# Attention kernel: the 16 block moves of a group staggered over the slabs 0, 2, 1, 3

**Profiler page.** One profiled execution on the slowest core, in us unless ns is written; L12 is line 12 of the kernel. 1 busy time (PEld: TensorE's weight loads), 2 busy tenths in 40 slices (PEclk: granted clock), 3 DMA queues, 4 the chain that ended last, 5 costly groups with the idle time before them and its releaser, 6 DMA issues.

```text
span 913.4 us, 14716 instructions
## 1 busy us (share of the span) xinstructions
PE 830.5 (91%) x3789; PEld 675.6 (74%) x3789; DVE 805.6 (88%) x908; ACT 692.3 (76%) x1005; POOL 690.5 (76%) x325
## 2 busy tenths in 40 slices
PE   1057999999999999999999999999999999999985
PEld 1045888887887888777888878888778788887873
DVE  7979889998989999988999989999889999999971
ACT  1058788887888888878888788888778888887861
POOL 0005888888888888887888788888788888888884
PEclk9999999999999999999999999999999999999997
DMA  9927788887898888888978878889888888898883
GB/s 339 409 90 177 167 227 227 217 226 198 229 247 221 216 228 217 214 211 218 247 224 213 227 200 225 208 230 245 230 210 221 213 223 211 223 238 232 208 224 110
DMA packets 82683, 201.94 MB, mean 221 GB/s; under 512 B 28912, under 2 KB 29424, under 8 KB 82672
## 3 DMA queue, kind: packets, MB, share of 16 engines
q1 hardware_dynamic: 54336, 153.16, 63.6%
q10 hardware_dynamic: 28336, 48.64, 18.3%
HBM read 50.60 MB, written 16.91 MB: 74 GB/s over the span
## 4 chain that ended last, share of the span: by engine, by line
PE 38%; DVE 20%; issue 13%; DMA 11%; SPq 11%; POOL 3%; ACT 3%; DVEq 1%; ACTq 1%; POOLq 0%
PE value_sums L634 15%; SPq L192 10%; DMA pt_raw<-turned 9%; DVE turned L495 7%; DVE neg_max L484 7%; PE scores L611 6%; PE scores L612 5%; PE scores L613 5%; POOL pt_low L245 3%; DVE stats L442 2%; PE projected L596 2%; PE projected L589 2%; DVE value_sums L508 2%; PE projected L590 1%; PE projected L591 1%
## 5 line engine op out<-in xcount | busy, mean ns | idle before, releaser
L245 POOL TENSOR_TENSOR pt_low<-pt_raw,pt_high 128x1024 fp32r<-128x1024 f32 x256 | 614.3, 2403 | 146.2 <-ACT pt_high L340 122.6
L495 DVE STREAM_TRANSPOSE turned<-probs 128x1024 f32<-128x1024 f32 x256 | 315.5, 1233 | 40.9 <-DMA pt_raw<-turned 38.7
L347 ACT ACTIVATE probs<-scores,neg_max 128x1024 f32<-128x1024 f32 x256 | 285.8, 1116 | 72.7 <-DVE neg_max L484 71.0
L340 ACT CAST pt_high<-pt_raw 128x1024 fp32r<-128x1024 f32 x256 | 267.6, 1045 | 88.1 <-DMA pt_raw<-turned 62.4
L484 DVE TENSOR_REDUCE neg_max<-scores 128x1 f32<-128x1024 f32 x256 | 308.6, 1205 | 20.3 <-PE scores L613 20.3
L611 PE MATMUL scores<-u_high,y_high 128*128 128x512 f32 x512 | 208.7, 408 | 14.0 <-DVE y_low L474 7.2
L612 PE MATMUL scores<-u_low,y_high 128*128 128x512 f32 x512 | 200.9, 392 | 0.0
L613 PE MATMUL scores<-u_high,y_low 128*128 128x512 f32 x512 | 200.5, 392 | 0.0
L634 PE MATMUL value_sums<-pt_high,v_high 128*128 128x512 f32 x512 | 140.6, 399 | 9.0 <-ACT pt_high L340 9.0
L634 PE MATMUL value_sums<-pt_low,v_high 128*128 128x512 f32 x512 | 136.6, 390 | 0.0
L634 PE MATMUL value_sums<-pt_high,v_low 128*128 128x512 f32 x512 | 136.5, 389 | 0.0
(11 more groups left out here) (61 smaller groups left out, 510.0 us busy)
## 6 DMA issues: line engine op xcount, KB each, us to landing
pt_raw<-turned SPq DMA_DIRECT2D x1024, 128.0 KB, 3.0
turned<-in_x SPq DMA_DIRECT2D x32, 512.0 KB, 8.8
inv_rows<-inverses ACTq DMA_DIRECT2D x64, 256.0 KB, 3.8
out_dram<-x_in ACTq DMA_DIRECT2D x32, 512.0 KB, 5.0
x_in<-in_x ACTq DMA_DIRECT2D x28, 512.0 KB, 4.7
x_in<-in_x SPq DMA_DIRECT2D x4, 512.0 KB, 6.8
inverses<-inv_sum ACTq DMA_DIRECT2D x64, 2.0 KB, 2.2
w_in<-in_w_kqv ACTq DMA_DIRECT2D x1, 192.0 KB, 4.3
```

The costliest lines, as they stand in the source:

```text
L245: nc.gpsimd.tensor_tensor(slab(pt_low[:, buf, a]), pt_raw[:, a, :], slab(pt_high[:, buf, a]).bitcast(F32), ALU.subtract).then_inc(pt_low_r ...
L340: nc.scalar.copy(pt_high[:, buf, a].rearrange("p m i -> p (m i)"), pt_raw[:, a, :]).then_inc(pt_high_ready, 1)
L347: nc.scalar.activation(probs[:, j % PROBS, :], scores[j % 2][:, :], ACT.Exp, bias=neg_max[:, s:s + 1], scale=1.0, accum_out=row_sum[:, s:s ...
L495: nc.vector.transpose(turned[:, buf, :, :, t, :].rearrange("p q m i -> p m q i"), probs[:, j % PROBS, :].rearrange("p (m q j) -> p m q j", ...
```

**Timings so far.**

| what | value |
|---|---|
| median of 3 runs | 922.97 us |
| profiled execution | 915.28 us |
| its span | 913.4 us |
| TensorE matmul | 830.5 us busy, 91% |
| VectorE | 805.6 us busy, 88% |
| ScalarE | 692.3 us busy, 76% |
| GpSimd | 690.5 us busy, 76% |
| moves (queue q1, with the x loads of SP) | 63.6% of 16 engines' span |
| queue q10 (ScalarE's) | 18.3% of 16 engines' span |
| mean traffic of all transfers | 221 GB/s |

**Task.**

```python
# x is (32, 128, 32, 32): 32 batches, 128 channels, 1024 tokens
mean = jnp.mean(x, axis=(0, 2, 3), keepdims=True)
var = jnp.var(x, axis=(0, 2, 3), keepdims=True)
t = (x - mean) * jax.lax.rsqrt(var + EPS)
t = t * gamma[None, :, None, None] + beta[None, :, None, None]
t = t.reshape(B, C, H * W).transpose(0, 2, 1)
q, k, v = jnp.split(t @ W_kqv.T + b_kqv, 3, axis=-1)
s = jnp.einsum('bnc,bmc->bnm', q, k) / scale          # scale = sqrt(128)
attn = jax.nn.softmax(s, axis=-1)
o = jnp.einsum('bnm,bmc->bnc', attn, v)
o = o @ W_proj.T + b_proj
return o.transpose(0, 2, 1).reshape(B, C, H, W) + x
```

**Modification.** The slabs are taken in the order 0, 2, 1, 3 by SP, ScalarE and GpSimd. The moves of neighbouring slabs in that order are interleaved by the table `STAGGER`, whose entries are (place of the slab in the order, which of its four moves); `TARGETS` gives the quarter that each move writes. The slabs read by successive moves are thus 0 0 0 2 0 2 1 2 1 2 1 3 1 3 3 3, where they were 0 0 0 0 1 1 1 1 2 2 2 2 3 3 3 3. The last move of the four slabs in turn stands at place 5, 10, 13 and 16 of the queue, where it was at 4, 8, 12 and 16; the first, with its wait for GpSimd, stands at 1, 4, 7 and 12, where it was at 1, 5, 9 and 13. Number, size and bytes of the moves are as they were.

```diff
@@ -28,6 +28,10 @@
 STORE_LAG, RELOAD_LAG = OUT_LAG + 1, OUT_LAG + 3
 BLOCK = 32
 BLOCKS = P // BLOCK
+SLABS = (0, 2, 1, 3)
+STAGGER = ((0, 0), (0, 1), (0, 2), (1, 0), (0, 3), (1, 1), (2, 0), (1, 2), (2, 1), (1, 3), (2, 2), (3, 0), (2, 3), (3, 1),
+           (3, 2), (3, 3))
+TARGETS = ((0, 2, 1, 3), (2, 0, 3, 1), (1, 3, 0, 2), (3, 1, 2, 0))
 CENTRE_STEPS, HIGH_STEP, LOW_STEP = (1, 2), 3, 3
 V_STEPS, V_HIGH_STEPS, V_LOW_STEPS = (3, 4), (4, 5), (4, 5)
 Y_STEPS, Y_HIGH_STEPS, Y_LOW_STEPS = (5, 6), (6, 7), (6, 2)
@@ -179,23 +183,19 @@
                              x_v[:, bass.ds(2 * pair + parity, 1), :].rearrange("p b t -> p (b t)"),
                              ).then_inc(x_ready[parity], 16)
 
-            def move(group, buf, a):
-
-                if a == 0:
-
-                    sp.wait_ge(turned_ready, (group + 1) * GROUP)
-                    sp.sem_inc(sp_waits)
-
-                after(sp, pt_low_ready, (group - 1) * BLOCKS + a + 1 if not isinstance(group, int) or group else 0)
-
-                for q in (0, 2, 1, 3):
+            def moves(group, buf):
+
+                sp.wait_ge(turned_ready, (group + 1) * GROUP)
+                sp.sem_inc(sp_waits)
+                for n, nth in STAGGER:
+                    if nth == 0:
+
+                        after(sp, pt_low_ready, (group - 1) * BLOCKS + n + 1 if not isinstance(group, int) or group else 0)
+
+                    a, q = SLABS[n], TARGETS[n][nth]
                     sp.dma_start(pt_raw[q * BLOCK:(q + 1) * BLOCK, a, :],
                                  turned[a * BLOCK:(a + 1) * BLOCK, buf, q].rearrange("p m t i -> p (m t i)"),
                                  ).then_inc(moved[a], 16)
-
-            def moves(group, buf):
-                for a in range(BLOCKS):
-                    move(group, buf, a)
 
             for rnd in range(STAT_ROUNDS):
                 for k in range(STAT_SLOTS):
@@ -235,12 +235,13 @@
                 nc.gpsimd.tensor_tensor(u_low[:, buf, s], u[:, buf, s], u_high[:, buf, s].bitcast(F32),
                                         ALU.subtract).then_inc(u_low_ready, 1)
 
-            def slab_low_part(group, buf, a):
-                if a == 0:
+            def slab_low_part(group, buf, n):
+                a = SLABS[n]
+                if n == 0:
 
                     after(pool, value_sums_ready, group - 1)
 
-                pool.wait_ge(pt_high_ready, group * BLOCKS + (a + 1))
+                pool.wait_ge(pt_high_ready, group * BLOCKS + (n + 1))
                 slab = lambda t: t.rearrange("p m i -> p (m i)")
                 nc.gpsimd.tensor_tensor(slab(pt_low[:, buf, a]), pt_raw[:, a, :], slab(pt_high[:, buf, a]).bitcast(F32),
                                         ALU.subtract).then_inc(pt_low_ready, 1)
@@ -331,8 +332,9 @@
                     s = slice((k - BANKS) * BANK, (k - BANKS + 1) * BANK)
                     nc.scalar.copy(v_high[:, buf, s], bank[:, :]).then_inc(proj_high, 1)
 
-            def slab_high_part(group, buf, a):
-                if a == 0:
+            def slab_high_part(group, buf, n):
+                a = SLABS[n]
+                if n == 0:
 
                     after(act, highs_used, group - 1)
 
```

**After the run.** New time over old: 1.0149, so slower.

The changed kernel takes 934.61 us, the median of 10 runs (927.15 to 938.30), against 920.75 us for the kernel before, also 10 runs. The ratio of the mean times is 1.0149 with a 95% interval of 1.0115 to 1.0183: it is slower, by some 14 us. Two runs of the kernel before, of 963.54 and 2951 us, are not part of the ratio.

The account below looks back on a forecast made before the run. The exchange moves, limited by the half read, were taken to hold up VectorE, with TensorE and the maximum, exponential and transpose chain binding right behind. Two thirds of VectorE's 38.7 us wait gained: 923 - 25 = 898 us, range 880 to 920.

Parts of the forecast that it names:

- The half of the partitions that is read limits the moves: Exchange of blocks between partitions: eight moves in succession read each half, taken as the limit; alternating the source should help.
- The time of an issue, 0.592 us, is held up by the transfers and can go toward 0.507 us: Queue of the moves: issue going from 0.592 toward its minimum of 0.507 us ends a group's 16 moves 1.4 us sooner.
- the expected gain of 1.4 us a group: Group's 16 moves: faster issues end them 1.4 us sooner, as long as VectorE's mean wait of 1.38 us.
- The exchange runs with little to spare: Steady part: 128 KB per 0.59 us, 221 GB/s, taken as the traffic's rate, with the transfer engines 83% busy.
- The opening loads moved 409 GB/s at the same busy digit: Opening loads from DRAM into all partitions: 409 GB/s, so the engines are slow later for a reason other than their count.
- VectorE's wait for the moves, 38.7 us, is on the path: VectorE before overwriting the turned buffer: 38.7 us in 28 waits, two thirds, 25 us, counted as gained.
- The writes already alternate: Exchange moves: writes already alternate between partition halves, so the source half was taken to be the limit.
- The strongest way to the other side: Queue of the moves: rate doesn't rise, queue blocks on slabs GpSimd still reads, about 930 us; slower had chance 0.09.
- The late slab part: Stagger in the queue: first two slabs end later, at the 5th and 10th move instead of the 4th and 8th.

**Why the prediction was wrong.**

**The main cause.** The change was forecast at 898 us and took 934.6 us. What costs most of the time is the order in which the changed kernel writes: before, successive moves wrote the lower and the upper half of the partitions in strict turn, and the new table of quarters breaks that turn in 5 places of each group's 16 moves. With only this done to the kernel before (all slabs, places, reads and waits as they were, the sequence of written halves taken from the changed kernel) it took 1.0131 times as long (1.0102 to 1.0160); the change itself took 1.0149 times (1.0115 to 1.0183). With 8 such places, from the plain order 0, 1, 2, 3 of the quarters, it took 1.0177 times (1.0131 to 1.0223).

**How it reaches the end.** The same 54336 packets of the moves' queue used 607 us of each engine's time instead of 581 us, both in the changed kernel and in that experiment. In the experiment the 16th move of an even group (all of VectorE's waits for moves stand before transposes of even groups) is issued 10.94 us after the first, as before (10.96 us), but the last slab lands at 16.02 us instead of 15.44 us, and VectorE, which may overwrite the transposed tiles of two groups before only then, waits 57.9 us in all instead of 38.7 us. Over all groups from 10 to 57 the 16th issue of the experiment is likewise where it was, 10.25 against 10.24 us. In the changed kernel VectorE's wait is 54.5 us.

**A second, smaller cause overlaps it.** The change also puts the second slab's last move at place 10 of the queue instead of 8, and ScalarE, which takes the slabs in order between its exponentials, waits for it. With that, the third slab begun one place earlier, and the writes strictly in turn, the kernel took 1.0086 times as long (1.0059 to 1.0112), ScalarE's wait before the second slab going from 15.9 to 44.5 us. It is 40.0 us in the changed kernel. The two don't add up: 1.0131 and 1.0086 would give 1.022 and the change measures 1.015. Where both were weakened (the second slab's end back at place 8 and 3 breaks instead of 5, by starting the third slab at place 9) the loss was gone, 1.0011 (0.9978 to 1.0045), and ScalarE's wait before the second slab was 1.4 us, though it still waited 103.0 us in all. Where only the breaks were cut to 3 it was 1.0094 (1.0059 to 1.0128).

**Step by step.**

- *The half of the partitions that is read limits the moves.* This is the step that failed first. With the stagger kept and the slabs in the order 0, 1, 2, 3, so that the half that is read changes 5 times in a group instead of 11, the kernel took 1.0165 times as long (1.0102 to 1.0227), which can't be told from the change's 1.0149. An effect of the reads under some 0.9% could hide there, but not the 2.7% that was forecast. By themselves, 16 moves took 12.1 us reading one half and 11.7 us reading both in turn, with packets of 0.286 and 0.289 us. The half that is read showed only between the moves of two queues: there 32 moves took 23.2 us all reading the lower half and 19.7 us reading opposite halves. The Trainium skill, "SBUF — State Buffer", section "Door 1: The DMA port swizzle (why `[64,N]` ≈ `[32,N]`)", says that partitions 0 to 63 sit on 8 of 16 ports and 64 to 127 on the other 8; the 23.2 and 19.7 us, and the 14.2 us for moves over all 128 partitions, agree with that. The section "Can I just issue two DMAs to hit both halves?" of the same page of the Trainium skill puts two concurrent transfers, one on each half, at only 6% over a single one. The 15% between 19.7 and 23.2 us is another comparison, of two queues with two, and no run here repeats the page's.
- *The time of an issue, 0.592 us, is held up by the transfers and can go toward 0.507 us.* Wrong. With nothing else running an issue still took 590 ns. The records give 0.507 us for the move that opens a group, which stands behind a wait, 0.52 us for the one that opens a slab, and 0.59 us for one issued right behind another, with 0.04 us between them. The minimum was another case of the same instruction, not a faster rate. In these runs one queue therefore starts such a move every 0.63 us (128 KB in 0.63 us is 208 GB/s), whatever it reads; the expected gain of 1.4 us a group had no source. One issue is really held up: the eighth of an even group takes 2.03 us on average in the kernel before (0.62 us in odd groups). In the changed kernel it takes 0.77 us, right after a stop of 1.15 us before the seventh, so nothing was gained there; what holds it isn't shown.
- *The exchange runs with little to spare: 128 KB in 0.59 us is 221 GB/s, and the traffic of the steady stretch stands at that rate.* The two numbers agree by chance. The 220 GB/s are of all transfers; the queue of the moves carried 153.16 MB in 913.4 us, 168 GB/s, and it also stood idle, waiting for VectorE's transposes:

```profile
SPq L187 <- DVE turned L495: 131.9, 62, 21.2
```

- *The opening loads moved 409 GB/s at the same busy digit, so the moves are slowed by the read half.* The digit of that slice is 9, and that of the steady slices mostly 8. The comparison was right in that moves of 32 partitions are dear to the engines: a move over 128 partitions with 1 KB in each has 8 packets of 0.0465 us on each engine, 0.37 us, while one over 32 partitions has 2 of 0.286 us, 0.57 us. It was wrong to lay this on the reads and to expect moves in one queue to overlap enough to mend it.
- *VectorE's wait for the moves, 38.7 us, is on the path, and two thirds of it can be gained.* The wait was the right one to look at, and it is where the main loss came in, with the sign turned: 54.5 us after. None of it was gained.
- *The writes already alternate.* True of the kernel before, and then taken for granted. The new table was read for its reads and not for its writes, though both stand in it; this is the term that the sum lacked.
- *The strongest way to the other side: the rate doesn't rise and the queue blocks on slabs that GpSimd still reads, about 930 us.* The rate didn't rise and the time was near, but that nearness is luck. The terms given, two moves of 0.59 us in half of the 64 groups, make 38 us and with 923 us 961 us, not 930 us; and the reason was only half right. The queue's wait for GpSimd did go from 11.5 to 62.3 us; with a second buffer for the third slab it fell to 22.1 us, the 16th issue over all groups was back at 10.25 us (10.24 before), and the kernel still took 1.017 times as long. The late slab part was right for the second slab and not for the first: where the first slab landed at 6.83 instead of 4.49 us while the second ended at place 8 again, with 3 breaks in the writes, the kernel took 1.0011 times as long.

**What stays open.** Why neighbouring writes in one half cost nearly 5% of packet time inside the kernel (0.253 to 0.265 us) and by themselves only 2% (0.286 to 0.291 us, measured once), and nothing where the reads alternated: 16 moves that all wrote the lower half then had packets of 0.285 us. Nor does the cost follow the number of breaks: the engine time is 581 us with none, 591 to 594 us with 3, 607 us with 5 and 609 us with 8. Inside the kernel ScalarE's queue transfers too, for 18.3% of the engines' time; that the two queues meet at the half which is written twice in a row would fit, but no run shows it.

**What to carry to other kernels.**

When moves go through one queue, write down the sequence of the written partitions as well as the read ones, before and after: an order that is meant to improve one side can spoil the other, and here the written side made the loss while the reads gave no gain that showed. Before a gain is drawn from a shorter issue, look at whether the shortest one is the same case as the median one, or the first after a wait. A wait that grew a lot is not yet the cause; a buffer that took most of it away, 62.3 to 22.1 us, left the time as it was, while an order of writes that left the 16th issue where it was made nearly the whole loss.

**What the runs showed of the hardware.**

- The order of four written quarters in one queue is worth 1.8% of this kernel's time: 0, 2, 1, 3 against 0, 1, 2, 3, with the same bytes and all slabs in their places (ratio 1.0177).
- Two queues that both read the lower half slow their own issues: the median issue was 1267 ns, against 612 ns where they read opposite halves and 590 ns on one queue alone.
- Sixteen moves of 128 KB on one queue took 11.6 us over 128 partitions and 12.1 us over 32, the last issue ending 10.2 and 10.3 us after the first began; on two queues it was 14.2 against 19.7 to 23.2 us for 32 moves.
